# Sums of squares of q and k: one wide square and a sum on VectorE, or four squares with ScalarE's accumulator

**Profiler page.** The page is one execution under the profiler, slowest core; times in us unless marked ns, Lnnn a source line. Parts: engine busy times, 40 slices in busy tenths (PEclk is TensorE's granted clock), DMA queues, the critical chain, the costliest instruction groups (busy, mean ns, idle before and its releaser), DMA issues. The chain is left out here.

```text
span 1089.6 us, 19966 instructions
## 1 busy us (share of the span) xinstructions
PE 1014.0 (93%) x6982; PEld 925.4 (85%) x6982; DVE 759.8 (70%) x2120; ACT 668.3 (61%) x1425; POOL 395.6 (36%) x482
## 2 busy tenths in 40 slices
PE   7799999999999999999999658889999999999995
PEld 6689878888888898798888548889999999999884
DVE  5777866787676877768777337644544787878895
ACT  5777667776767776677766224234333666666683
POOL 2554454455543455444454200271000123222232
PEclk8899999999999999999999889899999999999999
DMA  9500000000000000000000062497224322323221
GB/s 287 130 2 15 2 15 16 16 1 15 16 1 15 16 16 11 6 15 15 11 1 11 10 243 94 175 341 278 80 77 140 62 44 43 56 40 60 35 45 20
DMA packets 50843, 67.37 MB, mean 62 GB/s; under 512 B 9152, under 2 KB 46912, under 8 KB 49472
## 3 DMA queue, kind: packets, MB, share of 16 engines
q1 hardware_dynamic: 43600, 56.74, 16.4%
q0 software_dynamic: 7152, 9.46, 5.2%
HBM read 42.79 MB, written 23.40 MB: 61 GB/s over the span
## 5 line engine op out<-in xcount | busy, mean ns | idle before, releaser
L264 POOL TENSOR_TENSOR probs<-probs,rinv 128x256 f32<-128x256 f32 (+3 forms) x252 | 176.3, 731 | 179.7 <-DVE rinv L535 179.7
L1624 PE MATMUL gu<-xT_hi,ew_lo 128*128 128x256 f32 x640 | 181.1, 283 | 3.2 <-issue 2.6
L1626 PE MATMUL gu<-xT_hi,ew_hi 128*128 128x256 f32 x640 | 179.3, 280 | 0.0
L1625 PE MATMUL gu<-xT_lo,ew_hi 128*128 128x256 f32 x640 | 179.2, 280 | 0.0
L511 DVE CUSTOM_DVE_ANT_0 probs<-scores,mask 128x256 f32<-128x256 f32 (+3 forms) x252 | 118.9, 489 | 76.5 <-issue 76.4
L1122 POOL DMA_INDIRECT out<-y,meta x39 | 66.2, 1696 | 276.5 <-DVE y L1488 264.0
L343 ACT ACTIVATE probs<-probs,nbias,rq 128x256 f32<-128x256 f32 (+3 forms) x252 | 163.8, 652 | 0.0
L1624 PEld LDWEIGHTS gu<-xT_hi,ew_lo 128*128 128x128 f32 x640 | 121.7, 190 | 6.1 <-issue 6.1
L1164 ACT ACTIVATE h<-gu 128x512 f32<-128x512 f32 (+1 forms) x96 | 50.5, 526 | 120.3 <-PE gu L1626 120.3
L1625 PEld LDWEIGHTS gu<-xT_lo,ew_hi 128*128 128x128 f32 x640 | 121.6, 190 | 0.0
L1626 PEld LDWEIGHTS gu<-xT_hi,ew_hi 128*128 128x128 f32 x640 | 121.6, 190 | 0.0
(11 more groups left out here) (212 smaller groups left out, 2744.4 us busy)
## 6 DMA issues: line engine op xcount, KB each, us to landing
resident<-experts SPq DMA_DIRECT2D x10, 1920.0 KB, 8.6
slots_dram<-rows_out SPq DMA_DIRECT2D x2, 2120.0 KB, 19.1
xb<-x2n_dram SPq DMA_DIRECT2D x16, 256.0 KB
out<-y SPq DMA_DIRECT2D x16, 256.0 KB, 2.2
xb<-slots_dram SPq DMA_DIRECT2D x16, 256.0 KB
x_tok<-x SPq DMA_DIRECT2D x16, 128.0 KB, 2.4
probs<-Wq SPq DMA_DIRECT2D x8, 256.0 KB, 5.5
wo_raw<-Wo SPq DMA_DIRECT2D x4, 512.0 KB, 8.3
```

What stands on the lines that cost most here:

```text
L264: pool.tensor_tensor(row, row, scale, ALU.mult).then_inc(s_probs, 1)
L1624: nc.tensor.matmul(out_, a_lo, b_hi, start=first, stop=False)
L1625: nc.tensor.matmul(out_, a_hi, b_lo, start=False, stop=False)
L1626: return nc.tensor.matmul(out_, a_hi, b_hi, start=False, stop=last)
```

**Old kernel.**

| | before |
|---|---|
| median of 3 runs | 1090.81 us (1088.02 to 1093.07) |
| profiled execution, its own time | 1091.39 us |
| its span in the trace | 1089.6 us |
| PE busy | 1014.0 us (93%) |
| DVE busy | 759.8 us (70%) |
| ACT busy | 668.3 us (61%) |
| POOL busy | 395.6 us (36%) |
| chain that ended last | PE 31%, DVE 4%, DMA 2%, ACT 2% |

**Task.**

```python
# x: (4, 512, 256), 16 query heads, 4 key/value heads, head size 128, float32
def rms_norm(x, weight, eps=1e-6):
    var = jnp.mean(jnp.square(x), axis=-1, keepdims=True)
    return weight * (x * jax.lax.rsqrt(var + eps))

x1 = layernorm(x)
q = rms_norm((x1 @ Wq).reshape(B, S, 16, 128), gq)
k = rms_norm((x1 @ Wk).reshape(B, S, 4, 128), gk)
v = (x1 @ Wv).reshape(B, S, 4, 128)
attn = softmax(causal(q @ k.T * 128 ** -0.5))
x = x + (attn @ v) @ Wo
x = x + experts(layernorm(x))     # 8 routed experts (2 per token) and 2 shared; not touched
```

**Change tried.** Each head's 128 values of a copied piece now stand in rows of 129, whose last value is the square root of 128e-6. Four squares of 129 columns, one for each head, write their sum through ScalarE's accumulator straight to `ssq`. Each of them waits for the one before, as all write the same `squares` tile. VectorE's reduction is gone, and GpSimd waits for the four squares.

```diff
-        k_tok, kn = sb("k_tok", [P, KV * D]), sb("kn", [P, KV * D])
-        q_tok = sb("q_tok", [P, 2, GW])
-        squares = sb("squares", [P, 2, GROUP, D + 1])
+        k_tok, kn = sb("k_tok", [P, KV, D + 1]), sb("kn", [P, KV * D])
+        q_tok = sb("q_tok", [P, 2, GROUP, D + 1])
+        squares = sb("squares", [P, D + 1])
...
-            pool.memset(squares[:, :, :, D:D + 1], D * 1e-6).then_inc(s_const, 1)
+            pool.memset(k_tok[:, :, D:D + 1], sqrt(D * 1e-6)).then_inc(s_const, 1)
+            pool.memset(q_tok[:, :, :, D:D + 1], sqrt(D * 1e-6)).then_inc(s_const, 1)
...
                 n, slot = TOK_NO[f], KV if f[0] == "K" else f[2]
-                pool.wait_ge(s_ssq, n + 1)
+                pool.wait_ge(s_sq, GROUP * (n + 1))
...
-                                   k_tok[:, :].rearrange("p (g d) -> p g d", d=D),
+                                   k_tok[:, :, 0:D],
...
-                tok = k_tok[:, :] if kind == "K" else q_tok[:, g % 2, :]
-                nc.scalar.activation(tok, shared[n % 2][:, :], ACT.Copy).then_inc(s_tok, 1)
+                tok = k_tok if kind == "K" else q_tok[:, g % 2, :, :]
+                nc.scalar.activation(tok[:, :, 0:D], shared[n % 2][:, :].rearrange("p (h d) -> p h d", d=D),
+                                     ACT.Copy).then_inc(s_tok, 1)
 
             def square(f):
 
-                at = TOK_NO[f]
-                tok = k_tok[:, :] if f[0] == "K" else q_tok[:, f[2] % 2, :]
+                at, slot = TOK_NO[f], KV if f[0] == "K" else f[2]
+                tok = k_tok if f[0] == "K" else q_tok[:, f[2] % 2, :, :]
                 act.wait_ge(s_tok, at + 1)
-                if at >= 2:
-                    act.wait_ge(s_ssq, at - 1)
-                nc.scalar.activation(squares[:, at % 2, :, 0:D], tok.rearrange("p (h d) -> p h d", d=D), ACT.Square
-                                     ).then_inc(s_sq, 1)
+                if at == 0:
+                    act.wait_ge(s_const, 8)
+                if f[0] == "Q" and f[1]:
+                    act.wait_ge(s_rms, TOK_NO["Q", f[1] - 1, f[2]] + 1)
+                elif f[0] == "K" and f[1]:
+                    act.wait_ge(s_rms, TOK_NO["K", f[1] - 1, 0] + 1)
+                for h in range(GROUP):
+                    if at or h:
+                        act.wait_ge(s_sq, at * GROUP + h)
+                    nc.scalar.activation(squares[:, :], tok[:, h, :], ACT.Square, accum_out=ssq[:, slot, h:h + 1]
+                                         ).then_inc(s_sq, 1)
...
-            def sum_squares(f):
-
-                n, slot = TOK_NO[f], KV if f[0] == "K" else f[2]
-                dve.wait_ge(s_sq, n + 1)
-                nc.vector.tensor_reduce(ssq[:, slot, :], squares[:, n % 2, :, :], AX.X, ALU.add).then_inc(s_ssq, 1)
-
...
-                    last = turn(to, q_tok[:, g % 2, :], GROUP)
+                    for j in range(GROUP):
+                        last = nc.tensor.transpose(to[:, j * P:(j + 1) * P], q_tok[:, g % 2, j, 0:D], ident[:, :])
```

More of the change, by code:

```diff
@@ L151, in build_attention @@
         s_summed, s_added_x = sem("s_summed"), sem("s_added_x")
-        s_sq, s_ssq, s_rms, s_kn = sem("s_sq"), sem("s_ssq"), sem("s_rms"), sem("s_kn")
+        s_sq, s_rms, s_kn = sem("s_sq"), sem("s_rms"), sem("s_kn")
         s_scores, s_max, s_nbias, s_exp, s_rinv, s_probs = (
@@ L198, in _ @@
                              ).then_inc(s_wo_raw[n], 16)
-            sp.wait_ge(s_const, 9)
+            sp.wait_ge(s_const, 10)
             full_slots, half_slots = slots_dram[:FULL * ROWS, :], slots_dram[FULL * ROWS:, :]
@@ L227, in _ @@
                           base=TILES * P + a * P, channel_multiplier=1).then_inc(s_const, 1)
-            pool.wait_ge(s_const, 7)
+            pool.wait_ge(s_const, 8)
             pool.affine_select(out=ident[:, :], in_=ident[:, :], compare_op=ALU.not_equal, fill=1.0,
@@ L552, in _ @@
                 split_low(n)
-            sum_squares(("K", 0, 0))
             split_low(6)
             split_low(7)
-            sum_squares(("Q", 0, 0))
             split_low(8)
-            sum_squares(("Q", 0, 1))
             split_low(9)
@@ L579, in _ @@
                     row_inverse(s - 1)
-                    for f in middle(s - 1):
-                        if f in TOK_NO:
-                            sum_squares(f)
                 row_max(s, 2)
@@ L720, in mix @@
                     last.then_inc(s_mixed, 1)
-            pe.wait_ge(s_const, 9)
+            pe.wait_ge(s_const, 10)
             def stir(n):
```

**Predicted.** The prediction took TensorE to set the time where the change acts, busy 509 of 540 us, with ScalarE overfull in light stretches. Losses of 24 us (light), 8 (heavier) and 3 (start) made 35, so 1126 us, range 1100 to 1158.

**Effect.** The edit cost 1.9% of the run time.

| | before | after |
|---|---|---|
| median | 1091.58 us (4 runs, 1088.02 to 1093.07) | 1111.03 us (4 runs, 1110.68 to 1113.92) |
| ratio to before | | 1.0189, 95% interval 1.0158 to 1.0220 |
| span of the profiled execution | 1089.6 us | 1108.8 us |
| DVE busy | 759.8 us | 729.2 us |
| ACT busy | 668.3 us | 744.0 us |

The kernel became 19.5 us slower. All of it lies in attention: the experts' load of what attention wrote (`x_all`) is issued at 636.0 us before and at 655.5 us after, 19.5 us later, and from there to the end the two spans have 453.6 and 453.3 us left. TensorE's clock has no part in it, as the table shows.

What follows compares the result with a forecast made beforehand.

Steps and rivals of the forecast that it cites:

- Slower, 1126 us, range 1100 to 1158: Whole kernel: 35 us of loss, giving 1126 us; chance of slower 0.88, within 0.5% 0.07, faster by over 0.5% 0.05.
- Eight light stretches of 35 us with 3 us each, 24 us in all: Attention stretches of 35 us holding five pieces, TensorE busy 34.06 us: about eight, each losing 3 us with some waits kept.
- Four squares cost ScalarE 0.60 to 0.70 us each, 2.0 us more than before for a piece, 160 us in all: ScalarE, 80 pieces of q and k: four waiting squares take 2.6 us, replacing one of 628 ns; 160 us new work.
- The light stretch would need 36 us of ScalarE in 35: ScalarE in a light stretch: 26.1 us busy plus 10 for five pieces makes 36 in 35, which can't be hidden.
- The free time ahead of the copy, 65.2 us in 57 steps, is too little: Squares stand ahead of the copy of mixed values, where ScalarE was free only 65.2 us over 57 steps, 1.1 a step.
- Each of eight heavier stretches 1 us, 8 us in all: Eight stretches heavier than the light ones: 1 us of loss each, 8 us in all.
- The start 3 us: The start: 3 us of loss.
- Little of VectorE's sum is on the path: VectorE's removed sum, 662 ns for each of 80 pieces, 53 us: little on the path, as VectorE has 153 of 540 free.

**Why the direction was right and the sum was not.**

The main cause of the loss is the time for which the squares of one piece hold ScalarE. Four squares of 129 columns that wait for one another hold it 1.62 us, where one square of 512 columns held it about 0.52. ScalarE's next work in its fixed order, the copy of the mixed values, comes late; VectorE waits for it between two score maxima; TensorE waits for the maximum. With a tile for each square and without the waits among them, all else of the change kept, ScalarE was held 1.18 us and the kernel took 1092.8 us against 1111.0; with one unused square put in the place of the waits, so that ScalarE was held 1.61 us again, it took 1109.0 us. So 0.44 us for each of 80 pieces costs some 16 to 18 us, and the runs tell no difference between waiting and work. About 1 us of unused squares in the kernel before, its sum on VectorE kept, gave 1110.8 us: nothing else of the change is needed for the loss.

Point by point:

- *Slower, 1126 us, range 1100 to 1158.* It was slower, 1111 us. The forecast loss was 35 us, the measured one 19.5.
- *Eight light stretches of 35 us with 3 us each, 24 us in all.* The 3 us were right, the number of stretches was not, and this is the largest error of the sum. Only the four groups of steps in which a query tile meets one key tile, about 29 us each, lost 2.9 to 3.0 us, 11.8 us together. In the steps with two key tiles, which take about 36 us for a query tile, the kernel lost nothing (it lagged 11.3 us before one such tile and 11.0 behind it).
- *Four squares cost ScalarE 0.60 to 0.70 us each, 2.0 us more than before for a piece, 160 us in all.* This term of the sum was mis-sized. They start 0.44 us apart, and the piece costs 1.1 us more (1.62 less 0.52), 88 us in all. What the wait adds was sized about right: 0.14 us a square (0.44 less the 0.30 without it), where the prediction added 0.12 to 0.22 to the 0.48 us between two exponentials. The price was taken from exponentials of 128 columns, which take 487 ns where the square of 129 takes 313. The exponential has its bias and its scale in a column of SBUF each, the square has neither. In the kernel before, a copy of 512 columns takes 670 ns with such a scale (to `kT_hi`) and 598 without one (to `v_hi`), which points the same way, though the first also writes in another layout. The Trainium skill's page "ScalarE: Activation LUTs", in the section "What ACT_TABLE_LOAD costs", gives 186 ns and 0.833 ns a column, 93 ns more for each such operand: by it an estimate of 293 ns for the square and 479 for the exponential. The trace is near both, with 313 and 487.
- *The light stretch would need 36 us of ScalarE in 35.* With 1.1 us a piece it is 26.1 + 5.5 = 31.6 us, so ScalarE was not full, and yet the kernel lost 3.0 us in four steps. What failed is the reason. Fullness isn't needed; the squares need only outlast the product that the next copy waits for. In one such step of the kernel after, ScalarE was busy with squares until 344.4 us when the product was done at 343.7.
- *The free time ahead of the copy, 65.2 us in 57 steps, is too little.* Right: 20.5 us of it was left, and VectorE's wait for that copy rose from 1.8 to 25.8 us. But it wasn't the only place that mattered: with the squares moved behind the next step's first exponential that free time was 64.7 us again, VectorE's wait moved to the copies of turned probabilities (41.8 us), and the kernel took 1111.2 us. ScalarE's copies feed VectorE in more than one place, and the same work in front of another of them cost as much.
- *Each of eight heavier stretches 1 us, 8 us in all.* Too much: all steps outside the four light groups and the start lost 3.8 us together. It was 1.4 us in the twelve steps behind each of the first three light groups, about 118 us, and nothing behind the fourth.
- *The start 3 us.* It was 3.9 us up to the first copy of mixed values, and 1.0 without the waits among the squares.
- *Little of VectorE's sum is on the path.* Little, but not nothing: the sum cut to a fifth of its time made the kernel before 0.52% faster (0.30 to 0.74%), 5 us that the prediction left out on the gain side. Without the waits among the squares the kernel was only 0.28% slower (0.14 to 0.42%): it lagged 2.2 us at the ninth copy of mixed values and 2.2 at the last. That this gain and ScalarE's remaining cost cancel there is the likely reason, but no run shows the two apart.

What stays open: how much a better place could save. With the squares moved in the light steps alone the kernel took 1107.8 us, and its interval holds that of the change as it was.

**What to carry to other kernels.**

Price an instruction from a row of the same function and operands, not from one of the same width: here that was 313 against 487 ns. In this kernel the small instructions that wrote the same scratch tile had waits among themselves; with a tile for each the waits could go, and they had cost as much as work of the same length. A busy share is an average: ScalarE was busy for 28 of 35 us and still late at the copy that others waited for. The first 0.66 us a piece (1.18 less 0.52) cost about 8 us, an estimate from the 3 us that this kernel lost and the 5 us that the shorter sum gained in another run; the next 0.44 cost 16 to 18. Slack hides a delay up to a point, so ask at each wait how early the engine stood there, not how full it is. And when a cost is worked out for one stretch, count in the program how many such stretches there are.

**What the runs showed that was not expected.**

- An instruction that waits for the one before it on its own engine is dearer than it looks: back to back, the squares start 0.30 us apart, 0.09 us before the end of the accumulator's read ahead; with the wait, 0.44 us apart, 0.03 us after it. Most of this looks like work in the profile: of the 0.14 us only the 0.03 us count as idle, and ScalarE's busy time from 100 to 640 us is 430 us with the waits and 407 without.
- A delay of the same size cost about the same at two quite different places of ScalarE's order (1111.0 and 1111.2 us), though the waits it made were others.
